# Norms summed ahead of the seventh superround's value products, and the flag ahead of the fold's split

## The chip, the cores and the metric

The kernel runs on one core of a Trainium2 chip. The metric is the device time of one launch in microseconds (us), the median of several runs. A second number is the span: from the first to the last instruction of one profiled execution. Engines: PE (TensorE, products), DVE (VectorE), ACT (ScalarE), POOL (GpSimd) and SP (SyncE, which here starts most DMAs).

## What is computed

Eight batches of 512 tokens with 256 features, 16 heads of 16. Each batch is scaled by a style, normalised, and goes through attention with demodulated weights; a skip matrix is added, and the result goes through a product with a matrix in 8-bit integers (each row of the left side has its own scale), added to the input:

```
x1   = layernorm(x * s1)
q,k  = heads(x1 @ Wq.T * q_dc), heads(x1 @ Wk.T * k_dc)
v    = x1 @ Wv.T * v_dc * s2
y    = (softmax(q k.T / 4) v) @ Ww.T * w_dc + (v @ Wu.T) * u_dc
out  = x + round_int8(y / scale_y) @ round_int8(rhs / scale_r) * scale_y * scale_r
```

The styles s1, s2 come from the batch's condition row, and the factors `*_dc` from the weights and styles.

## The kernel before

The work of a batch `t` is cut into eight superrounds (`i` = 0 to 7, written out in one loop on PE, L1407 to L1415). In each, PE makes the scores of one round (four heads against 128 keys and 512 queries), the products of the probabilities with the values for the two rounds before, the scores of the next round, and then a *fill*: a piece of other work of this or of neighbouring batches (`fill`, L1259). ACT takes the exponentials of the scores (L540). Fills use three work banks of PSUM in turn (`NW`); the lists in `step_fills` (L33) number the uses, and a piece claims its bank when the use three before it has been read (`claim`, L1036; the semaphore `work_freed`).

The exponentials are taken without subtracting the row's maximum where that is safe. To know it, the kernel bounds the scores of batch `a = t + 1` ahead of its start. POOL squares the high parts of queries and keys (L421); PE sums the squares by head (`norms`, L1127, four products); DVE takes the maximum over tokens (`largest_norms`, L686); PE turns the column of maxima into a row (`norms_transposed`, L1136); DVE multiplies, takes the maximum and compares it (`bound_flag`, L692), which gives a flag, 1 where it is safe. Three engines read the flag and branch on it: PE (`row_maxima`, L1142), SP (`load_shift`, L279), DVE (`row_shift`, L706). Where it is 1, each only raises semaphores; where it is 0, the row maxima are computed. The first scores of the next batch wait for what SP raises (`shift_loaded`, L1049). In this data the flag is 1.

Also ahead of the next batch, PE multiplies value and skip weights (`skip_matrix` on PE, L1104, called the *fold*), and DVE splits the result into a high and a low part (`skip_matrix` on DVE, L664, the *split*, L614 and L615). The next batch's first value products wait for the split (`fold_ready`, L1119).

Before the change the order around these pieces was: on PE, the fill of superround 6 is the fold and then the norm sums, that of superround 7 the turn of the maxima, the next batch's first value products (L1124), a transposition of the quantised output (L1213), and the branch. On DVE, in one fixed order written out in L993 to L1018: the low parts of queries and keys, the normalising of the next input, the output's second half (`add_skip(z, 1)`, L770), the normalising of the attention's result (L756), the scaling of an FFN product (L814, from the third batch on), the quantiser of the output's second half (`quantise(z, 1)`, L778 to L787, ending with `y_int`), then split, maximum, flag, and the first value rows.

```
                skip_matrix(a)
                largest_norms(a)
                bound_flag(a)
                v_and_skip(a, 0)
```

A *passage* is the step from batch t to batch t + 1; there are seven. The first (t = 0) has no output to quantise, the second (t = 1) no FFN product to scale.

Of the kernel before, what the change touches and what calls it, by code (L numbers as in the profile page):

```python
# [13 lines left out]
P = 128  # L14
# [18 lines left out]
def step_fills(t, last):  # L33

    a, z, y = t + 1, t - 1, t - 2
    if t == 0:
        return [[("row", 0, 0), ("row", 0, 1), ("v", t, 0), ("v", t, 1), ("v", t, 2)],
                [("v", t, 3), ("xt", a, 0), ("xt", a, 1)],
                [("rhs", 0, 0)],
                [("q", a, 0), ("k", a, 0)],  # L40
                [("q", a, 1), ("k", a, 1)],
                [("rhs", 0, 1)],
                [("fold", a, 0), ("norms", a, 0)],
                [("v", a, 0), ("rhs", 0, 2)]]
    if t == last:
        return [[("v", t, 1), ("v", t, 2)],
                [("v", t, 3), ("yqt", y, 1)],
                [("y", z, 0), ("ffn", y, 0), ("ffn", y, 1)],
                [("y", z, 1)],
                [("yqt", z, 0)],  # L50
                [("yqt", z, 1)],
                [("ffn", z, 0), ("ffn", z, 1)],
                [("y", t, 0), ("y", t, 1)]]
    ffn = [[("ffn", y, n)] if y >= 0 else [] for n in range(2)]
    return [[("v", t, 1), ("v", t, 2)],
            [("v", t, 3), ("xt", a, 0), ("xt", a, 1)] + ([("yqt", y, 1)] if y >= 0 else []),
            [("y", z, 0)] + ffn[0],
            [("q", a, 0), ("k", a, 0)],
            [("q", a, 1), ("k", a, 1)],
            [("y", z, 1)] + ffn[1],  # L60
            [("fold", a, 0), ("norms", a, 0)],
            [("v", a, 0), ("yqt", z, 0)]]


def adaln_ffn_kernel(nc, x, cond, wq, wk, wv, ww, wu, rhs, out):
    B, S, H = x.shape
# [37 lines left out]
    with ctx:  # L104
# [6 lines left out]
        ident = sb("ident", [P, P])  # L111
# [483 lines left out]
        def _(dve):  # L595
# [350 lines left out]
            for t in range(B):  # L946
# [60 lines left out]
                    right_integers()  # L1007
                if z >= 0:
                    quantise(z, 1)
                skip_matrix(a)  # L1010
                largest_norms(a)
                bound_flag(a)
                v_and_skip(a, 0)
                if t == 0:
                    right_scales()
# [16 lines left out]
        def _(pe):  # L1032
# [103 lines left out]
            def norms_transposed(a):  # L1136

                pe.wait_ge(norms_ready, a + 1)
                bank = work[:, USE[("norms", a, 0)] % NW, :]
                transpose(bank[0:1, 0:P], norm_max[:, :]).then_inc(work_ready, 1)  # L1140

            def row_maxima(a, uses_done):  # L1142
                pe.wait_ge(flag_ready, a + 1)
# [115 lines left out]
            def fill(t, i):  # L1259
# [46 lines left out]
                elif i == 6:  # L1306
                    if last:
                        int_product(z, 0)
                        int_product(z, 1)
                    else:  # L1310
                        skip_matrix(a)
                        norms(a)
                else:
                    if last:
                        last_output(t, 0, 0)
                        last_output(t, 1, 0)
                    else:
                        norms_transposed(a)
                        values(a, 0)
                        if first:  # L1320
                            right_scales()
                        else:
                            quantised_transposed(z, 0)
                        row_maxima(a, USES_BY[t])
# [82 lines left out]
            for t in range(B):  # L1407
                for i in range(SUPER):
                    r = t * ROUNDS + 2 * i
                    scores_of(r)  # L1410
                    if r > 0:
                        values_of(r - 2)
                        values_of(r - 1)
                    scores_of(r + 1)
                    fill(t, i)  # L1415
            values_of(B * ROUNDS - 2)
# [41 lines left out]
```

## Time and profile before

| what | value |
|---|---|
| device time, median of 3 runs | 442.47 us (442.47, 437.61, 443.26) |
| span of the profiled execution | 436.7 us; the page gives no device time of its own for it |
| busy share of PE, DVE, ACT, POOL | 94%, 65%, 68%, 25% |
| mean granted clock of TensorE | 0.976 of full speed |

How to read it: a busy share is the time in which an engine has an instruction in work, over the span. Weight loads of PE are counted apart and lie beside its products. One fp32 product can be recorded as two instructions. In the rows further down, a time is counted from the span's start, and what stands in brackets at a row's end is the engine's idle time ahead of it and what ended it.

### The profile page before, as it was taken

What the parts mean: (1) busy time and instruction counts of PE and PEld (TensorE: products, weight loads), DVE (VectorE), ACT (ScalarE), POOL (GpSimd) and SP (SyncE); (2) the same over time, 40 slices, a digit from 0 to 9 for tenths busy, and PEclk for the clock granted to TensorE, in tenths of its full rate; (3) what the DMA queues carried; (4) which work ended last, traced back from release to release, by engine and by line L of the source; (5) the groups of instructions that cost most, each with busy time, mean ns of one, the idle gap of its engine ahead of it and who ended that gap; (6) DMA issues with size and microseconds to landing.
All of it is one profiled execution on the core that took longest, in us unless ns stands there. A gap on an engine that the chain in (4) does not pass through costs nothing.

```text
span 436.7 us, 7394 instructions
## 1 busy us (share of the span) xinstructions
PE 409.7 (94%) x2544; PEld 219.2 (50%) x2544; DVE 285.2 (65%) x634; ACT 295.2 (68%) x341; POOL 107.2 (25%) x115
## 2 busy tenths in 40 slices
PE   8987989999999999999999999999999999999894
PEld 7874634345544455455444554445545445453363
DVE  7645467355974778667876688577875656547455
ACT  3524377868786687768776778768777778688711
POOL 7274204200321023400450034202350043003201
PEclk9886889999999999999999999999999999999999
DMA  5399127943599229923796239922892089602021
GB/s 156 117 138 129 23 99 109 132 58 96 82 128 135 75 65 134 156 68 96 124 133 138 96 71 132 182 56 77 136 147 89 36 113 137 139 2 97 2 98 48
DMA packets 29325, 44.18 MB, mean 101 GB/s; under 512 B 3880, under 2 KB 15144, under 8 KB 29256
## 3 DMA queue, kind: packets, MB, share of 16 engines
q1 hardware_dynamic: 27040, 38.31, 51.9%
q0 software_dynamic: 1040, 3.70, 2.7%
q10 hardware_dynamic: 1200, 1.59, 2.4%
q8 instruction: 25, 0.41, 0.4%
q14 instruction: 20, 0.16, 0.2%
HBM read 14.17 MB, written 4.25 MB: 42 GB/s over the span
## 4 chain that ended last, share of the span: by engine, by line
PE 80%; DVE 5%; DMA 5%; issue 4%; ACT 3%; SPq 2%; ACTq 0%; DVEq 0%
PE o_acc L1073 27%; PE scores L1059 19%; PE work L1101 10%; PE work L1124 9%; PE work L1184 6%; PE work L1112 3%; ACT probs L540 3%; DMA k_stack<-parts 2%; DMA y_q<-in_L_cond_k_weight_dram 1%; PE work L1227 1%; PE work L1034 1%; SPq L275 1%; SPq L282 1%; DMA x_res<-in_L_cond_u_weight_dram 1%; PE work L1199 1%
## 5 line engine op out<-in xcount | busy, mean ns | idle before, releaser
L540 ACT ACTIVATE probs<-scores 128x1024 f32<-128x1024 f32 x256 | 247.5, 1024 | 88.3 <-PE scores L1059 88.3
L1073 PE MATMUL o_acc<-probs,v_aug 128*32 128x512 f32 x1024 | 124.2, 603 | 0.0
L1059 PE MATMUL scores<-q_stack,k_stack 50*128 50x512 f32 x512 | 97.7, 454 | 14.2 <-SPq L284 7.1
L1059 PEld LDWEIGHTS scores<-q_stack,k_stack 50*128 50x128 f32 x512 | 40.1, 186 | 88.5 <-ACT probs L540 63.7
L1073 PEld LDWEIGHTS o_acc<-probs,v_aug 128*32 128x32 f32 x1024 | 26.8, 109 | 59.6 <-issue 57.2
L1124 PE MATMUL work<-vs_w,x_t 128*128 128x512 f32 x192 | 53.6, 424 | 0.0
L421 POOL TENSOR_TENSOR squares<-parts 128x512 bf16<-128x512 f32 x30 | 31.2, 1041 | 72.6 <-ACT parts L524 72.6
L379 POOL TENSOR_TENSOR rstd<-var_eps,half 128x4 f32<-128x4 f32 x8 | 8.3, 1039 | 147.8 <-DVE var_eps L633 145.4
L1124 PEld LDWEIGHTS work<-vs_w,x_t 128*128 128x128 f32 x192 | 36.4, 199 | 13.5 <-issue 6.1
L1101 PE MATMUL work<-x_t,qk_w 128*128 128x512 f32 x168 | 43.0, 404 | 0.0
L429 POOL TENSOR_TENSOR res<-res,x_res 128x512 f32<-128x512 f32 x15 | 19.1, 1279 | 78.5 <-DVEq L820 78.5
L1101 PEld LDWEIGHTS work<-x_t,qk_w 128*128 128x128 f32 x168 | 30.4, 188 | 11.8 <-issue 5.0
L677 DVE TENSOR_TENSOR v_aug<-work,rows 128x128 f32<-128x128 f32 x64 | 15.6, 286 | 27.5 <-PE work L1124 27.2
L733 DVE SCALAR_TENSOR_TENSOR den<-o_acc,in_half,den 128x512 f32<-128x512 f32 x16 | 12.0, 751 | 28.2 <-PE o_acc L1073 26.7
L1184 PE MATMUL work<-w_demod,o_n 128*128 128x256 f32 x112 | 27.9, 392 | 0.0
L1184 PEld LDWEIGHTS work<-w_demod,o_n 128*128 128x128 f32 x112 | 20.1, 189 | 7.3 <-issue 5.1
L770 DVE TENSOR_TENSOR y_q<-work,skip 128x512 f32<-128x512 f32 x16 | 11.0, 687 | 12.6 <-PE work L1184 11.5
L405 POOL TENSOR_SCALAR wv_scaled<-wv_nat,cols 128x256 f32<-128x256 f32 x16 | 14.6, 924 | 15.8 <-DVEq L668 15.7
L621 DVE TENSOR_TENSOR x_sb<-x_sb,rows 128x1024 f32<-128x1024 f32 x7 | 8.6, 1226 | 15.0 <-DMA rows<-in_cond_dram 13.2
L1112 PE MATMUL work<-wu_t,wv_scaled 128*128 128x256 f32 x64 | 15.9, 391 | 0.0
L814 DVE SCALAR_TENSOR_TENSOR res<-work,y_scale,rhs_scale_row 128x256 f32<-128x256 f32 x28 | 12.2, 479 | 5.1 <-PE work L1227 3.6
L524 ACT ACTIVATE parts<-work 128x512 fp32r<-128x512 f32 x14 | 8.4, 597 | 9.9 <-PE work L1101 9.9
(161 smaller groups left out, 454.4 us busy)
## 6 DMA issues: line engine op xcount, KB each, us to landing
q_stack<-parts SPq DMA_DIRECT2D x96, 128.0 KB, 6.2
k_stack<-parts SPq DMA_DIRECT2D x88, 128.0 KB, 8.1
x_res<-in_x_dram SPq DMA_DIRECT2D x8, 512.0 KB, 5.6
x_sb<-in_x_dram SPq DMA_DIRECT2D x7, 512.0 KB, 5.0
out_dram<-res POOLq DMA_DIRECT2D x7, 512.0 KB, 10.3
rows<-rows_dram SPq DMA_DIRECT2D x7, 384.0 KB, 4.0
rows<-in_cond_dram SPq DMA_DIRECT2D x8, 128.0 KB, 4.9
k_stack<-parts ACTq DMA_DIRECT2D x8, 128.0 KB, 9.4
```

Of the source, the lines that this page charges most:

```text
L405: last = nc.gpsimd.tensor_scalar(wv_scaled[:, c, :], wv_nat[:, c, :], cols[:, a, 2 + c:3 + c], None, ALU.mult)
L421: nc.gpsimd.tensor_tensor(squares[:, n, :], parts[:, n, 0, :], parts[:, n, 0, :], ALU.mult).then_inc(squares_ready, 1)
L429: nc.gpsimd.tensor_tensor(res[:, two, :], res[:, two, :], x_res[:, two, :], ALU.add).then_inc(res_added, 1)
L540: nc.scalar.activation(probs[:, r % RING, pair:pair + 2, :], scores[:, pair:pair + 2, :], ACT.Exp).then_inc(exp_done, 1)
L677: nc.vector.tensor_tensor(v_aug[:, k, :, e * D:(e + 1) * D].rearrange("p (n e j) d -> p n e j d", e=2, j=4)[:, :, e, :, :], both[:, 0:H].r ...
L814: last = nc.vector.scalar_tensor_tensor(res[:, q, :], bank[:, k * H:(k + 1) * H], y_scale[:, z % 2, q:q + 1], rhs_scale_row[:, :], ALU.mul ...
L1059: last = nc.tensor.matmul(scores[:, 2 * (u % 2) + e, :], k_stack[top:top + ROWS, t % 2, head, kt * P:(kt + 1) * P], q_stack[top:top + ROWS ...
L1073: last = nc.tensor.matmul(o_acc[DV * j:DV * (j + 1), :], v_aug[:, kt, 4 * g + j, :], probs[:, r % RING, 2 * (j % 2) + j // 2, :], start=(k ...
L1101: last = nc.tensor.matmul(bank, lhs, right, start=(n == 0), stop=(n == len(operands) - 1))
L1112: last = nc.tensor.matmul(bank[:, hc * H:(hc + 1) * H], wv_scaled[:, c, hc * P:(hc + 1) * P], wu_t[:, c, :], start=(c == 0), stop=(c == HC ...
L1124: last = nc.tensor.matmul(bank, lhs, right, start=(n == 0), stop=(n == len(operands) - 1))
L1184: last = nc.tensor.matmul(bank[:, k * H:(k + 1) * H], o_n[:, c, tok], w_demod[:, z % 2, c, :], start=(c == 0), stop=(c == HC - 1))
```

## The change

Three things are done, for the passages (t = 0 to 6):

- On PE the norm sums move from the end of superround 6's fill to a place between its first scores and its value products. The turn of the maxima moves from the start of superround 7's fill to a place behind superround 6's value products, ahead of its second scores. The fold stays the fill of superround 6, now alone.
- The turn is written as a plain product with the identity instead of a transpose (also in the prologue).
- On DVE the maximum and the flag move ahead of the split. In the numbering of the work banks, norms and fold change places.

```
@@ -40,7 +40,7 @@
                 [("q", a, 0), ("k", a, 0)],
                 [("q", a, 1), ("k", a, 1)],
                 [("rhs", 0, 1)],
-                [("fold", a, 0), ("norms", a, 0)],
+                [("norms", a, 0), ("fold", a, 0)],
                 [("v", a, 0), ("rhs", 0, 2)]]
     if t == last:
         return [[("v", t, 1), ("v", t, 2)],
@@ -58,7 +58,7 @@
             [("q", a, 0), ("k", a, 0)],
             [("q", a, 1), ("k", a, 1)],
             [("y", z, 1)] + ffn[1],
-            [("fold", a, 0), ("norms", a, 0)],
+            [("norms", a, 0), ("fold", a, 0)],
             [("v", a, 0), ("yqt", z, 0)]]
 
 
@@ -1007,9 +1007,9 @@
                     right_integers()
                 if z >= 0:
                     quantise(z, 1)
-                skip_matrix(a)
                 largest_norms(a)
                 bound_flag(a)
+                skip_matrix(a)
                 v_and_skip(a, 0)
                 if t == 0:
                     right_scales()
@@ -1137,7 +1137,8 @@
 
                 pe.wait_ge(norms_ready, a + 1)
                 bank = work[:, USE[("norms", a, 0)] % NW, :]
-                transpose(bank[0:1, 0:P], norm_max[:, :]).then_inc(work_ready, 1)
+                nc.tensor.matmul(bank[0:1, 0:P], norm_max[:, :], ident[:, :], start=True, stop=True
+                                 ).then_inc(work_ready, 1)
 
             def row_maxima(a, uses_done):
                 pe.wait_ge(flag_ready, a + 1)
@@ -1309,13 +1310,11 @@
                         int_product(z, 1)
                     else:
                         skip_matrix(a)
-                        norms(a)
                 else:
                     if last:
                         last_output(t, 0, 0)
                         last_output(t, 1, 0)
                     else:
-                        norms_transposed(a)
                         values(a, 0)
                         if first:
                             right_scales()
@@ -1408,9 +1407,13 @@
                 for i in range(SUPER):
                     r = t * ROUNDS + 2 * i
                     scores_of(r)
+                    if i == 6 and t < B - 1:
+                        norms(t + 1)
                     if r > 0:
                         values_of(r - 2)
                         values_of(r - 1)
+                    if i == 6 and t < B - 1:
+                        norms_transposed(t + 1)
                     scores_of(r + 1)
                     fill(t, i)
             values_of(B * ROUNDS - 2)
```

PE, the third batch: from the end of superround 5 over superrounds 6 and 7 to the branch. L1059 are scores, L1073 the products with the values, L1112 the fold, L1132 the norm sums, L1034 with `norm_max` the turn. Before:

```order
L1059 MATMUL scores<-q_stack,k_stack 128x512 x4
L1073 MATMUL o_acc<-probs,v_aug 32x512 x8
L1059 MATMUL scores<-q_stack,k_stack 128x512 x4
L1112 MATMUL work<-wu_t,wv_scaled 128x256 x4
L1132 MATMUL work<-squares,head_ones 32x512 x4
L1059 MATMUL scores<-q_stack,k_stack 128x512 x4
L1073 MATMUL o_acc<-probs,v_aug 32x512 x8
L1059 MATMUL scores<-q_stack,k_stack 128x512 x4
L1034 MATMUL work<-ident,norm_max 1x128
L1124 MATMUL work<-vs_w,x_t 128x512 x6
L1213 MATMUL work<-ident_b,y_int 128x128 x4
L1145 TENSOR_LOAD flag
```

With the change (L1140 is the turn; the lines behind it have moved by one):

```order
L1059 MATMUL scores<-q_stack,k_stack 128x512 x4
L1132 MATMUL work<-squares,head_ones 32x512 x4
L1073 MATMUL o_acc<-probs,v_aug 32x512 x8
L1140 MATMUL work<-ident,norm_max 1x128
L1059 MATMUL scores<-q_stack,k_stack 128x512 x4
L1112 MATMUL work<-wu_t,wv_scaled 128x256 x4
L1059 MATMUL scores<-q_stack,k_stack 128x512 x4
L1073 MATMUL o_acc<-probs,v_aug 32x512 x8
L1059 MATMUL scores<-q_stack,k_stack 128x512 x4
L1124 MATMUL work<-vs_w,x_t 128x512 x6
L1214 MATMUL work<-ident_b,y_int 128x128 x4
L1146 TENSOR_LOAD flag
```

The norm sums went ahead of the first value products, the turn from behind the fourth scores to ahead of the second scores.

DVE in the same batch, the end of its order: L783 and L787 end the quantiser, L614 and L615 are the split, L689 is the maximum, L703 the flag. Before:

```order
L783 TENSOR_SCALAR y_q<-y_q,y_inv 128x256 x2
L787 TENSOR_SCALAR y_int<-y_q 128x512
L614 CAST vs_w<-work 128x2x256
L615 TENSOR_TENSOR vs_w<-work,vs_w 128x2x256
L689 TENSOR_REDUCE norm_max<-work 128x1
L694 COPY norm_row<-work 1x128
L697 TENSOR_TENSOR norm_prod<-norm_row 1x16
L699 TENSOR_REDUCE bound<-norm_prod 1x1
L703 TENSOR_SCALAR flag<-bound 1x1
```

With the change:

```order
L783 TENSOR_SCALAR y_q<-y_q,y_inv 128x256 x2
L787 TENSOR_SCALAR y_int<-y_q 128x512
L689 TENSOR_REDUCE norm_max<-work 128x1
L694 COPY norm_row<-work 1x128
L697 TENSOR_TENSOR norm_prod<-norm_row 1x16
L699 TENSOR_REDUCE bound<-norm_prod 1x1
L703 TENSOR_SCALAR flag<-bound 1x1
L614 CAST vs_w<-work 128x2x256
L615 TENSOR_TENSOR vs_w<-work,vs_w 128x2x256
```

The five instructions from the maximum to the flag went from behind the split to ahead of it; the quantiser still stands ahead of both.

## Rows read from the trace of the kernel before

**Rows 1.** The page: busy time of the engines, and the granted clock in 40 slices.

```profile
PE 409.7 (94%) x2544; PEld 219.2 (50%) x2544; DVE 285.2 (65%) x634; ACT 295.2 (68%) x341; POOL 107.2 (25%) x115
...
PEclk9886889999999999999999999999999999999999
```

**Rows 2.** The list of waits: us in total, times, longest us.

```profile
PE scores L1059 <- SPq L284: 7.1, 7, 1.1
```

**Rows 3.** Timeline of PE at the fifth passage: start us, us, instructions [idle before].

```profile
268.30 1.92 PE L1073 MATMUL o_acc<-probs,v_aug 128*32 128x512 f32 x16
270.16 0.73 PE L1059 MATMUL scores<-q_stack,k_stack 50*128 50x512 f32 x4
...
272.75 0.40 PE L1132 MATMUL work<-squares,head_ones 128*32 128x512 bf16 x4
273.07 0.87 PE L1059 MATMUL scores<-q_stack,k_stack 50*128 50x512 f32 x4
...
276.39 0.27 PE L1034 MATMUL work<-ident,norm_max 128*1 128x128 f32 x1
276.42 1.65 PE L1124 MATMUL work<-vs_w,x_t 128*128 128x512 f32 x6
277.91 0.40 PE L1213 MATMUL work<-ident_b,y_int 128*128 128x128 bf16 x4
279.35 0.73 PE L1059 MATMUL scores<-q_stack,k_stack 50*128 50x512 f32 x4 [1.05 <-SPq L284]
```

**Rows 4.** Timeline of DVE at the fifth passage.

```profile
267.31 0.69 DVE L770 TENSOR_TENSOR y_q<-work,skip 128x512 f32<-128x512 f32 x1 [0.50 <-PE work L1184]
...
272.05 0.83 DVE L787 TENSOR_SCALAR y_int<-y_q 128x512 bf16<-128x512 f32 x1
272.85 0.69 DVE L614 CAST vs_w<-work 128x512 fp32r<-128x512 f32 x1
...
274.52 0.69 DVE L689 TENSOR_REDUCE norm_max<-work 128x1 f32<-128x512 f32 x1 [0.25 <-DVE vs_w L615]
```

**Rows 5.** PE's sequencer at the fifth passage: ns min/median/max, first and last start.

```profile
L1040 PEldq EVENT_SEMAPHORE  x1: 51/51/51, 275.7 to 275.7; - x1
...
L1145 PEldq TENSOR_LOAD <-flag x1: 305/305/305, 277.8 to 277.8; - x1
...
L1051 PEldq EVENT_SEMAPHORE  x1: 51/51/51, 279.1 to 279.1; - x1
```

**Rows 6.** Timeline of DVE and of PE in the prologue.

```profile
30.52 0.68 DVE L689 TENSOR_REDUCE norm_max<-work 128x1 f32<-128x512 f32 x1
...
31.25 0.27 PE L1034 MATMUL work<-ident,norm_max 128*1 128x128 f32 x1 [1.46 <-DVE norm_max L689]
```

**Rows 7.** Timeline of DVE and of PE at the second passage.

```profile
128.65 0.43 DVE L787 TENSOR_SCALAR y_int<-y_q 128x512 bf16<-128x512 f32 x1
...
127.36 0.73 PE L1059 MATMUL scores<-q_stack,k_stack 50*128 50x512 f32 x4
```

**Rows 8.** Timeline of DVE and of PE at the first passage.

```profile
77.97 0.68 DVE L839 TENSOR_SCALAR rhs_q<-work 128x512 bf16<-128x512 f32 x1
...
79.07 1.92 PE L1073 MATMUL o_acc<-probs,v_aug 128*32 128x512 f32 x16
```

**Rows 9.** Timeline of PE, the clock keepers ahead of the prologue's norm sums.

```profile
27.82 1.50 PE L1339 MATMUL work<-ident,ones 128*128 128x128 f32 x12
```

**Rows 10.** PE in the first batch; then stretches: us, PE, PEld, DVE, ACT, POOL busy, PEclk.

```profile
60.30 3.02 PE L1073 MATMUL o_acc<-probs,v_aug 128*32 128x512 f32 x16
63.25 1.22 PE L1059 MATMUL scores<-q_stack,k_stack 50*128 50x512 f32 x4
...
37.10:47.30 10.20, 9.85 (x22) 6.20 (x21) 5.51 (x18) 2.47 (x3) 4.27 (x5) 0.50 0.89 108
57.90:61.00 3.10, 1.64 (x13) 0.66 (x16) 0.94 (x1) 3.10 (x5) 0.00 (x0) 1.00 0.43 150
61.00:64.40 3.40, 3.40 (x16) 0.72 (x8) 3.03 (x12) 0.96 (x2) 0.86 (x1) 0.50 0.01 2
```

More of the change, by code:

```diff
@@ L42, in step_fills @@
                 [("rhs", 0, 1)],
-                [("fold", a, 0), ("norms", a, 0)],
+                [("norms", a, 0), ("fold", a, 0)],
                 [("v", a, 0), ("rhs", 0, 2)]]
@@ L60, in step_fills @@
             [("y", z, 1)] + ffn[1],
-            [("fold", a, 0), ("norms", a, 0)],
+            [("norms", a, 0), ("fold", a, 0)],
             [("v", a, 0), ("yqt", z, 0)]]
@@ L1009, in _ @@
                     quantise(z, 1)
-                skip_matrix(a)
                 largest_norms(a)
                 bound_flag(a)
+                skip_matrix(a)
                 v_and_skip(a, 0)
@@ L1139, in norms_transposed @@
                 bank = work[:, USE[("norms", a, 0)] % NW, :]
-                transpose(bank[0:1, 0:P], norm_max[:, :]).then_inc(work_ready, 1)
+                nc.tensor.matmul(bank[0:1, 0:P], norm_max[:, :], ident[:, :], start=True, stop=True
+                                 ).then_inc(work_ready, 1)
             def row_maxima(a, uses_done):
@@ L1311, in fill @@
                         skip_matrix(a)
-                        norms(a)
                 else:
@@ L1317, in fill @@
                     else:
-                        norms_transposed(a)
                         values(a, 0)
@@ L1410, in _ @@
                     scores_of(r)
+                    if i == 6 and t < B - 1:
+                        norms(t + 1)
                     if r > 0:
@@ L1413, in _ @@
                         values_of(r - 1)
+                    if i == 6 and t < B - 1:
+                        norms_transposed(t + 1)
                     scores_of(r + 1)
```

## The prediction

> **What bounds the kernel now.** I read the shares of the engines first. TensorE (PE) is busy for 94% of the span and no other engine for more than 68% [rows 1], so this kernel lives on PE's queue, and a microsecond in which PE stands still in the middle of a batch is a microsecond of the whole. Next came the list of waits. In all seven passages from one batch to the next, PE sits idle ahead of the first scores, 7.1 us in total, and the list puts it down to SyncE's branch on the flag [rows 2]. Last came the timeline of PE and of VectorE (DVE) around one such passage, the fifth, which the reader should follow row by row, as the whole sum is made there [rows 3, 4].
>
> PE runs gapless through the seventh superround: scores, the value products at 268.30, scores at 270.16, the fold, the four norm sums at 272.75, the next superround's scores at 273.07. It stops only at 277.91 + 0.40 = 278.31, until 279.35: the idle 1.05 [rows 3]. DVE meanwhile is busy in an almost closed chain that starts at 267.31, when PE has delivered the output's second half: addition, normalising, the FFN product's scaling, the quantiser, whose last instruction starts at 272.05, and the fold's split at 272.85. The maximum of the norms starts only at 274.52 [rows 4], and its turn is made by PE at 276.39, in the eighth superround [rows 3]. So the flag is late because it stands behind the split and behind that turn.
>
> **Part 1: the boundary gap goes.** The flag is now worked out some 3 us earlier. Does that remove the gap? PE's sequencer reads the flag itself, at 277.8, right after the flag is written, and the branch leads it to the next batch's first wait at 279.1: 1.3 us of its own [rows 5]. That would stay if the sequencer came late. It doesn't: it passed the last claim of a work bank at 275.7 [rows 5], while the array started the products behind that claim only at 277.91 [rows 3]. It is 2.2 us ahead, so with the flag ready its 1.3 us lie under the array's work. I take the whole gap: **-7.1 us** [rows 2]. Bounds: 0 and -7.1.
>
> **Part 2: the new wait.** PE now sums the norms before the value products and turns their maximum straight behind them, ahead of the second scores. The turn waits for DVE's maximum, and DVE's order puts that behind the whole quantiser of the output's second half, which is unchanged. Everything behind the waiting turn on PE is held up: the second scores, the fold, and with the scores ScalarE's exponentials. Nothing on PE can pass it: the order is fixed in the program.
>
> The fifth passage: PE would reach the turn at 270.16 + 0.32 = 270.48 (the four sums take 273.07 - 272.75 = 0.32 and now stand ahead) [rows 3]. DVE's maximum can start where the split started, 272.85, and takes 0.69 [rows 4]: 273.54. In the prologue, where PE waited for just this maximum, the turn started 31.25 - (30.52 + 0.68) = 0.05 behind it [rows 6]. So 273.59, and the stall is 273.59 - 270.48 = **3.11 us**. The third to the seventh passage have these rows at the same distances, to within 0.02: five times, 15.6. In the second passage there is no FFN product to scale yet and the chain is shorter: the quantiser ends at 128.65 + 0.43 = 129.08, the maximum 0.69 + 0.05 later at 129.82, against PE at 127.36 + 0.32 = 127.68 [rows 7]: 2.14. In the first there is no quantiser; DVE is through at 77.97 + 0.68 = 78.65, before PE's value products start at 79.07 [rows 8], and the maximum hides under those 1.92 us: nothing. Sum **+17.7 us**. DVE loses nothing by it: the split waits for the fold, which comes later too, and the value products of the next batch that wait for the split stand a superround behind.
>
> **Part 3: small change.** The turn is no longer a transpose but a plain float32 product of 128 columns. The trace before has such products as clock keepers: the six ahead of the prologue's norms (L1394) are twelve records, so two each, and the twelve took 1.50 [rows 9], 0.25 for one product. The transpose delayed what followed by 276.42 - 276.39 = 0.03 [rows 3]. Seven times 0.22: **+1.5 us**. Bounds: 0 (half a dozen hidden in the drain of the products before) and 1.8 (0.25 each). The norm sums no longer stand between fold and scores, and ScalarE's copies of the accumulator (behind which those scores waited, 0.87 where 0.73 is usual [rows 3]) are long done after a stall: 7 x 0.14 = **-1.0 us**; bounds 0 and -1.0. The norm sums themselves only move: 0. Their inputs are ready: the key's low part, which frees the bank, stands ahead of the row of 267.31 on DVE. SyncE takes its branch earlier and then waits for the exponentials as before; GpSimd's scaling of the next weights starts later with the split, a whole batch before it is used: 0.
>
> So far 17.7 + 1.5 - 1.0 - 7.1 = **+11.1 us**.
>
> **Part 4: the clock.** PE has not stood still for 3 us in the steady part before, where its granted clock is full [rows 1]. The nearest row is early in the first batch: from 57.9 to 61.0 PE was busy for only 1.64 of 3.10 us, and from 61.0 to 64.4 the granted clock was 0.50, that is 1.2 GHz instead of 2.4 [rows 10]. The value products then took 3.02 instead of 1.92 and the scores 1.22 instead of 0.73 [rows 3, 10]: 1.59 us lost. Against it: PE idles for about 1.05 us at the passages [rows 2, 3], and the clock holds there [rows 1]. A stall of 3.11 is as long as the whole stretch from 57.9 on, with nothing in it. I charge one such fall to each of the five long stalls and none to that of 2.14: 5 x 1.59 = **+8.0 us**. Bounds: 0 and 6 x 1.59 = 9.5; longer falls are a rival.
>
> The Trainium skill (TensorE: Matmul & The Clock Gate, Why this matters for your kernels) warns of idle gaps between bursts of products, after which the clock is back at its lower level. By that rule each long stall pays (+19.1 in all); by the passages' rows alone none would (+11.1). No run before shows a stall of this length in the steady part.
>
> **Sum.** 11.1 + 8.0 = **+19.1 us**. The profiled execution has a span of 436.7; the fastest of the three runs shown is 437.61, 0.9 above it, so the profile is of that kind, and with the change it would read some 456.7. The median is 442.47, and the mean of the three is 441.1. What separates the runs isn't in the trace, so I add the sum to the mean: 441.1 + 19.1 = 460.2, **460 us**.
>
> **The rivals.**
> *Stall without a fall of the clock.* For it: the gaps of 1.05 at the passages, behind which the clock held [rows 1, 2]. 441.1 + 11.1 = 452.2. Chance 0.15.
> *The clock stays down longer.* From 37.1 to 47.3 it was at 0.50 for 10.2 us in a row [rows 10], three times 3.4. Then each stall pays 3 x 1.59 = 4.8, five of them 23.9: 441.1 + 11.1 + 23.9 = 476.1. Against it: behind the stall come the fold and full products, as from 61.0 on, when it was back after 3.4. Chance 0.05.
> *The gap stays.* If PE's sequencer does not run ahead over the new wait, its 1.3 us of branch stay at each passage and the flag's earliness is worth nothing: 460.2 + 7.1 = 467.3, the change not doing what its name says. Against it: the 2.2 us of lead [rows 3, 5]. Chance 0.07.
> *Not slower: the maximum comes in time.* The point that decides is DVE's backlog behind the output's second addition. A passage saves 1.05 + 0.14 - 0.22 = 0.97; once the stall is under that, the change pays. For that the quantiser must be through by about 270.7 in the fifth passage instead of 272.85, 2.1 us earlier. For it: in the second passage the quantiser's last instruction took 0.43 instead of 0.83 [rows 4, 7], so such rows can be shorter, and the first passage has no stall at all. Against it: the second passage, a microsecond shorter, still stalls. With no stall: 441.1 - 7.1 - 1.0 + 1.5 = 434.5, less than 2% under the median. Chance 0.05.
>
> **How the numbers follow.** The forecast itself has 0.68, its own range 455 to 466 (fastest run to slowest, with the clock's bounds). The range reaches down towards the case without falls (452.2, or 448.7 on the fastest run) and up past the case in which the gap stays: 450 to 470. Outside lie the long falls, the case without stall and tails, about 0.18. The bound of what a measurement of this kernel tells from no change is 2%, 8.8 us: 433.6 to 451.3. Slower by more: 0.90. Within: most of the case without stall (0.03) and a third of that without falls (0.05): 0.08. Faster by more: 0.02.
>
> **What would show it.** In the profile after, PE's row of the turn (L1140) has an idle of about 3.1 in the last five passages, 2.1 in the second and none in the first, released by DVE's maximum; the idle ahead of the scores at the passages is gone; the granted clock shows falls to 0.50 behind the long stalls, with value products or folds of nearly double length. Wrong in part 2, and with it in sign, if DVE's maximum ends before the value products; wrong in part 1 if the scores still wait at the passages; wrong in part 4 if the clock row stays full or stays low for more than one such stretch.

## The result and the profile after

The changed kernel takes 461.63 us (median of four runs, 457.88 to 464.61), the kernel before 442.87 (four runs beside them, 437.61 to 444.58). The ratio is 1.0434, with a 95% interval of 1.0339 to 1.053: slower, by 18.8 us, where 460 was forecast. One thing has to be known to read these numbers: executions of either kernel fall into two groups some 5 to 6 us apart (before 437 to 439 and 441 to 445, with the change 457.9 to 459.1 and 464.2 to 464.6), mostly because PE sometimes stops for instructions that are fetched too late (experiment 8). Group against group the change costs 20 to 21 us.

The page of the profile after, an execution of 464.61 us: the span, the engines' busy time, and the granted clock in 40 slices.

```profile
span 462.8 us, 7410 instructions
...
PE 421.2 (91%) x2552; PEld 222.6 (48%) x2552; DVE 285.0 (62%) x634; ACT 295.6 (64%) x341; POOL 107.5 (23%) x115
...
PEclk9987989989989999799989999899989999899999
```

The span rose by 26.1 us (436.7 before), PE's busy time by 11.5 [rows 1]. So over half of the loss is time in which PE stands still, and the rest is PE working longer on almost the same instructions. The clock's row says why: it was 9 from the eighth slice on, and now has an 8 or 7 about every fourth.

The list of waits (total, times, longest):

```profile
PEld o_acc L1073 <- issue: 62.5, 178, 4.2
...
PE work L1140 <- DVE norm_max L689: 19.1, 7, 3.1
```

The wait on SyncE's branch [rows 2] is gone from the list, all 7.1 us. In its place PE's turn waits for DVE's maximum. One of the seven waits, 1.46, is the prologue's and was there before [rows 6]; the other six are 17.7 us. The first row is of the weight loads; "issue" means that they waited for nothing that the profile knows. Its longest, 4.2, is the stop at the fetch, of which more below.

The fifth passage, PE and then DVE, to be laid beside [rows 3, 4]:

```profile
283.43 0.40 PE L1132 MATMUL work<-squares,head_ones 128*32 128x512 bf16 x4
283.65 1.89 PE L1073 MATMUL o_acc<-probs,v_aug 128*32 128x512 f32 x16
288.65 0.38 PE L1140 MATMUL work<-ident,norm_max 128*1 128x128 f32 x2 [3.11 <-DVE norm_max L689]
288.96 0.73 PE L1059 MATMUL scores<-q_stack,k_stack 50*128 50x512 f32 x4
289.62 3.02 PE L1112 MATMUL work<-wu_t,wv_scaled 128*128 128x256 f32 x8
292.57 1.22 PE L1059 MATMUL scores<-q_stack,k_stack 50*128 50x512 f32 x4
...
298.12 0.73 PE L1059 MATMUL scores<-q_stack,k_stack 50*128 50x512 f32 x4
```

```profile
287.17 0.83 DVE L787 TENSOR_SCALAR y_int<-y_q 128x512 bf16<-128x512 f32 x1
287.92 0.68 DVE L689 TENSOR_REDUCE norm_max<-work 128x1 f32<-128x512 f32 x1
...
292.68 0.69 DVE L614 CAST vs_w<-work 128x512 fp32r<-128x512 f32 x1 [2.66 <-PE work L1112]
```

PE is through with the value products at about 285.5 and turns the maxima only at 288.65, 3.11 later. DVE is the one it waits for: the quantiser ends in the row of 287.17, the maximum follows it and ends at 287.92 + 0.68 = 288.60, 0.05 ahead of the turn. At the end of the passage the scores of the next batch start at 298.12, straight behind the transposition of the output, without an idle entry; before, there were 1.05 us [rows 3].

Stretches behind the stalls of the second, the third and the fifth passage: length, busy time of PE, PEld, DVE, ACT, POOL, granted clock, DMA share, GB/s.

```profile
133.40:136.80 3.40, 3.40 (x10) 2.05 (x11) 0.74 (x4) 1.94 (x2) 0.00 (x0) 0.50 1.07 128
184.60:191.50 6.90, 6.83 (x22) 3.80 (x26) 2.07 (x7) 2.56 (x3) 0.67 (x1) 0.51 1.09 137
288.60:290.40 1.80, 1.75 (x10) 1.08 (x11) 0.74 (x4) 0.90 (x1) 0.65 (x1) 1.00 1.12 141
290.40:293.90 3.50, 3.50 (x14) 1.93 (x16) 1.19 (x2) 1.53 (x3) 0.00 (x0) 0.51 1.10 140
293.90:297.30 3.40, 3.40 (x24) 1.42 (x21) 0.20 (x1) 2.59 (x4) 1.83 (x2) 1.00 0.63 167
```

Behind each the clock is at 0.50, the level of 1.2 GHz. The fifth passage shows the usual course: full for the first 1.8 us of work, half for 3.4, full again. In the third passage it was half for 6.9 us. From the turn to the next batch's scores the fifth passage took 298.12 - 288.65 = 9.47 us; experiment 5 has the same work without a fall in 286.42 - 278.49 = 7.93. The falls behind the six stalls, taken so, cost 1.5 in five passages and 3.05 in the third, 10.8 us in all.

Last, PE at the start of the second batch:

```profile
88.41 1.05 PE L1073 MATMUL o_acc<-probs,v_aug 128*32 128x512 f32 x5
92.78 3.43 PE L1073 MATMUL o_acc<-probs,v_aug 128*32 128x512 f32 x11 [3.32 <-issue]
96.14 0.73 PE L1059 MATMUL scores<-q_stack,k_stack 50*128 50x512 f32 x4
```

The value products of 1.9 us stand still in their middle for 3.32, with nothing to wait for that the profile knows, and then run at half clock. From 88.41 to 96.14 are 7.73 us for work that is usually done in 1.85: 5.9 us, which the profile of before did not have.

So the two profiles differ by: stalls +17.7, gap -7.1, clock behind the stalls +10.8, the stop +5.9, the turn and the scores about +1; the sum is 28.3, the spans differ by 26.1. Of the 2.2 us too many, 1.6 lie in the first 65 us: scores that start at 67.40 before start at 65.76 after, and up to there the profile after has 6.8 us less at half clock (13.6 against 20.4).

The fifth batch, from its first scores to those of the sixth, has neither the start nor the stop in it: 279.35 - 231.77 = 47.58 us before, 298.12 - 246.89 = 51.23 after. The 3.65 are the stall of 3.11, the fall of the clock with 1.54, the turn with 0.28 and the scores with -0.14, less the gap of 1.05: 3.74.

### The profile page after: what moved, and what is told of

It reads as the page before. It is cut to its first block, busy times and chain, and to the rows that moved or that the text cites. A ratio compares the mean times of both kernels' runs of the same rounds, so it can differ in the third digit from the quotient of the medians.

```text
span 462.8 us, 7410 instructions
## 1 busy us (share of the span) xinstructions
PE 421.2 (91%) x2552; PEld 222.6 (48%) x2552; DVE 285.0 (62%) x634; ACT 295.6 (64%) x341; POOL 107.5 (23%) x115
## 3 DMA queue, kind: packets, MB, share of 16 engines
q10 hardware_dynamic: 1200, 1.59, 2.3%
## 4 chain that ended last, share of the span: by engine, by line
PE 78%; DVE 12%; issue 3%; ACT 3%; DMA 2%; SPq 1%; DVEq 0%; POOL 0%; POOLq 0%
PE o_acc L1073 24%; PE scores L1059 17%; PE work L1124 11%; PE work L1101 9%; PE work L1185 5%; PE work L1112 4%; ACT probs L540 3%; DMA k_stack<-parts 2%; PE work L1338 1%; DVE res L814 1%; DVE y_q L770 1%; DVE amax L778 1%; DVE o_n L756 1%; DVE y_int L787 1%; SPq L275 1%
## 5 line engine op out<-in xcount | busy, mean ns | idle before, releaser
L1073 PE MATMUL o_acc<-probs,v_aug 128*32 128x512 f32 x1024 | 127.1, 609 | 3.3 <-issue 3.3
L1059 PE MATMUL scores<-q_stack,k_stack 50*128 50x512 f32 x512 | 99.7, 463 | 7.0 <-ACT probs L540 6.0
L1059 PEld LDWEIGHTS scores<-q_stack,k_stack 50*128 50x128 f32 x512 | 40.5, 191 | 78.7 <-ACT probs L540 56.0
L1073 PEld LDWEIGHTS o_acc<-probs,v_aug 128*32 128x32 f32 x1024 | 27.7, 111 | 65.9 <-issue 62.5
L1101 PEld LDWEIGHTS work<-x_t,qk_w 128*128 128x128 f32 x168 | 30.4, 188 | 11.5 <-issue 4.8
L1112 PE MATMUL work<-wu_t,wv_scaled 128*128 128x256 f32 x64 | 22.8, 517 | 0.0
L1140 PE MATMUL work<-ident,norm_max 128*1 128x128 f32 x16 | 3.4, 302 | 19.1 <-DVE norm_max L689 19.1
L770 DVE TENSOR_TENSOR y_q<-work,skip 128x512 f32<-128x512 f32 x16 | 11.0, 687 | 12.6 <-PE work L1185 11.5
L1112 PEld LDWEIGHTS work<-wu_t,wv_scaled 128*128 128x128 f32 x64 | 15.3, 251 | 6.0 <-issue 3.4
(161 smaller groups left out, 458.9 us busy)
```

The costliest lines, as they stand in the source:

```text
L770: link(nc.vector.tensor_tensor(y_q[:, two, :], bank.rearrange("p (k o) -> p k o", k=2), skip[:, z % 2, two, :], ALU.add))
L1059: last = nc.tensor.matmul(scores[:, 2 * (u % 2) + e, :], k_stack[top:top + ROWS, t % 2, head, kt * P:(kt + 1) * P], q_stack[top:top + ROWS ...
L1073: last = nc.tensor.matmul(o_acc[DV * j:DV * (j + 1), :], v_aug[:, kt, 4 * g + j, :], probs[:, r % RING, 2 * (j % 2) + j // 2, :], start=(k ...
L1101: last = nc.tensor.matmul(bank, lhs, right, start=(n == 0), stop=(n == len(operands) - 1))
L1112: last = nc.tensor.matmul(bank[:, hc * H:(hc + 1) * H], wv_scaled[:, c, hc * P:(hc + 1) * P], wu_t[:, c, :], start=(c == 0), stop=(c == HC ...
```

## The experiments

**1. The flag ahead of the quantiser.** If the stall is DVE's backlog and nothing else, another order on DVE takes it away with PE's order untouched:

```
+                largest_norms(a)
+                bound_flag(a)
                 if z >= 0:
                     quantise(z, 1)
-                largest_norms(a)
-                bound_flag(a)
                 skip_matrix(a)
```

> The changed kernel, with DVE's maximum and flag moved ahead of the quantiser of the output's second half; PE's order is that of the change. Theory (the stall is DVE's backlog): DVE's maximum starts some 3 us earlier, the stall of 3.1 falls to under 0.5 at each passage, the granted clock stays full behind it, the idle ahead of the scores at the passages stays gone, and the split comes so late that the value products may wait up to 0.5 us: a sum of -7.1 - 1.0 + 1.8 + 7 x 0.5 at most, 435 to 440 us, ratio 0.98 to 1.0 to before. Rival (PE's turn in this place costs by itself, whatever DVE does, by the plain product or by the sequencer): the time stays over 455. Rival (the boundary gap is not worth its 7 us): 443 to 447.

Measured: 438.37 us beside 442.17 (ratio 0.9963, 0.988 to 1.0047); the two groups are 432.2 to 433.2 and 438 to 441.5, against 435.3 to 438.6 and 441.5 to 445.2. PE and DVE at the fifth passage:

```profile
264.67 1.89 PE L1073 MATMUL o_acc<-probs,v_aug 128*32 128x512 f32 x16
266.76 0.38 PE L1140 MATMUL work<-ident,norm_max 128*1 128x128 f32 x2 [0.20 <-DVE norm_max L689]
...
274.35 0.40 PE L1214 MATMUL work<-ident_b,y_int 128*128 128x128 bf16 x4
274.68 0.73 PE L1059 MATMUL scores<-q_stack,k_stack 50*128 50x512 f32 x4
```

```profile
264.90 0.87 DVE L814 SCALAR_TENSOR_TENSOR res<-work,y_scale,rhs_scale_row 128x256 f32<-128x256 f32 x2
266.02 0.69 DVE L689 TENSOR_REDUCE norm_max<-work 128x1 f32<-128x512 f32 x1 [0.24 <-DVE res L814]
...
267.99 0.14 DVE L703 TENSOR_SCALAR flag<-bound 1x1 int32<-1x1 f32 x1
```

The maximum now follows the FFN product's scaling, PE idles 0.20 ahead of the turn, the flag is written at 267.99, the gap stays gone (274.35, then 274.68), and the clock does not fall anywhere from 61.5 to 430 us. The time is where the theory had it, far from the one rival's 455, and under the 443 to 447 of the other, by which the gap is not worth its 7 us. The 0.5 us allowed for the value products weren't needed: the split is through at 272.36, they start at 272.84. The ratio of the medians alone would not tell this kernel from that of before; the profiles do: the fifth batch takes 46.78 us here and 47.58 before.

**2. The turn one superround later.** PE makes the turn behind the eighth superround's first scores, DVE's order is maximum, split, flag, and the work banks are numbered as before the change.

```
                     if i == 6 and t < B - 1:
                         norms(t + 1)
+                    if i == 7 and t < B - 1:
+                        norms_transposed(t + 1)
                     if r > 0:
                         values_of(r - 2)
                         values_of(r - 1)
-                    if i == 6 and t < B - 1:
-                        norms_transposed(t + 1)
...
                 largest_norms(a)
-                bound_flag(a)
                 skip_matrix(a)
+                bound_flag(a)
```

> Norm sums as in the change; the turn stands behind the first scores of the eighth superround, and DVE's order is maximum, split, flag. Theory: the maximum (ready about 3.1 us behind the first value products' end) now has the second scores and the fold to hide under, so no stall over 0.2; the flag is ready about 1 us before PE's sequencer needs it, so the gap ahead of the next batch's scores is gone too: -7.1 - 1.0 + 1.8, some 435 to 437 us, ratio 0.98 to 0.99. Rival (the flag is still too late for the sequencer): a gap of 0.3 to 0.8 remains and the time is within 1% of before. Rival (early norm sums cost by themselves): slower than before.

Measured: 438.73 (ratio 0.9945, 0.9882 to 1.0009), groups 432.9 to 434.6 and 438.6 to 441.5. PE at the fifth passage:

```profile
276.68 0.27 PE L1140 MATMUL work<-ident,norm_max 128*1 128x128 f32 x1
276.69 0.63 PE L1073 MATMUL o_acc<-probs,v_aug 128*32 128x512 f32 x3
...
280.88 0.40 PE L1214 MATMUL work<-ident_b,y_int 128*128 128x128 bf16 x4
281.21 0.73 PE L1059 MATMUL scores<-q_stack,k_stack 50*128 50x512 f32 x4
```

No idle ahead of the turn, none ahead of the scores at 281.21. Its flag is written some 2.5 us ahead of those scores, and that is early enough, so the theory holds for the stall and the gap. The median misses its 435 to 437 by 2 us, with seven of twelve runs in the upper group. The early norm sums cost next to nothing: the fifth batch takes 46.85 us, against 46.78 in experiment 1. What costs is a turn that asks for the maximum before DVE can have it.

**3. PE kept at work in the stall.** Twelve plain products into a free bank ahead of the turn (eight in the second passage), so that PE waits as long but does not idle.

```
                     if i == 6 and t < B - 1:
+                        if t > 0:
+                            keep_clock(claim("fold", t + 1, 0), 8 if t == 1 else 12)
                         norms_transposed(t + 1)
```

> The changed kernel, with 12 plain products into the fold's bank (8 in the second passage, none in the first) ahead of the waiting turn; they fill the stall and end before it does, so the wait keeps its length. Theory (idling brings the clock down, and that is the second part of the loss): no half clock behind the stalls, some 11 us less than the changed kernel, 449 to 453 us. Rival (the clock falls for another reason, or its falls cost nothing on the path): 459 to 464. Rival (the products delay the turn): over 464.

Measured: one run at 449.33, three at 458.1 to 458.9, beside 442.17 for before. The forecast of 449 to 453 met one run of four, and the others are nearer to the rival's 459, so the time alone settles nothing. The profile (of a run at 458.94) does. PE at the fifth passage:

```profile
283.35 2.94 PE L1338 MATMUL work<-ident,ones 128*128 128x128 f32 x24
286.52 0.38 PE L1140 MATMUL work<-ident,norm_max 128*1 128x128 f32 x2 [0.23 <-DVE norm_max L689]
...
287.50 1.99 PE L1112 MATMUL work<-wu_t,wv_scaled 128*128 128x256 f32 x8
...
294.44 0.73 PE L1059 MATMUL scores<-q_stack,k_stack 50*128 50x512 f32 x4
```

The fillers end just before the turn, the idle left is 0.23, and the fold behind takes 1.99 instead of 3.02. From the turn to the next batch's scores it is 294.44 - 286.52 = 7.92 us, against 9.47 with the change. In this profile the clock does not fall behind any of the six stalls, and the fifth batch takes 49.68 us where the change takes 51.23, though the turn comes no earlier. So it is idling that brings the clock down, and a fall costs 1.55. The profiled run also has two stops at a fetch (3.04 and 1.04 us idle), with a fall of the clock beside the first, and 20.4 us at half clock ahead of 65 us (13.6 in the profile after), which hides part of the gain in its time; whether the run at 449.33 was without them can't be said, as it has no profile.

**4. The kernel before, again.** No edit.

> The kernel before, once more, for a second profile. Its runs lie near 437.6 and near 443 to 444.6. Theory: the 6 us between them are a stop of PE of about 3.3 us at an instruction fetch, seen in the profile of the changed kernel in the second batch, with the fall of the clock behind it (1.6 us); a profile of an execution near 443 shows such a stop, one near 437.6 none. Rival: the two groups differ by the clock's falls in the first 65 us, and no stop is seen in either. Ratio 1.0 either way.

Measured: 436.92, 438.22, 442.46, 444.55. The profiled execution was the one at 436.92: no stop, and the clock's falls ahead of 65 us are fewer than in the first profile of before (6.8 us at half instead of 10.2 in the longest). That fits the theory, but says nothing of a run at 443; experiment 8 has such a run.

**5. The maximum inside the quantiser.** A stall of half the size: DVE's maximum stands behind the quantiser's reciprocal, ahead of its last three instructions.

```
                 link(nc.vector.reciprocal(y_inv[:, two], scale))
+                if between is not None:
+                    largest_norms(between)
```

> The changed kernel, with DVE's maximum between the quantiser's reciprocal and its last three instructions; the flag stays behind the quantiser. Theory: the maximum starts 1.45 us earlier than in the changed kernel (62 + 83 hundredths of the two steps it passes), so the five long stalls are 1.6 to 1.7 us and the second passage's about 1.1. If the clock falls behind stalls of 1.6 as it did behind 2.12, the time is 442 + 1.8 + 6 to 9 = 450 to 453; if it holds, 442 + 1.8 = 442 to 446. Rival (the stall does not follow DVE's order one to one): stalls over 2.5.

Measured: 447.76 (442.71 to 450.68; ratio 1.0095, 1.0 to 1.019), in groups of 442.7 to 445.2 and 450.3 to 450.7. PE at the fifth passage:

```profile
278.49 0.38 PE L1143 MATMUL work<-ident,norm_max 128*1 128x128 f32 x2 [1.72 <-DVE norm_max L689]
278.80 0.73 PE L1062 MATMUL scores<-q_stack,k_stack 50*128 50x512 f32 x4
...
286.42 0.73 PE L1062 MATMUL scores<-q_stack,k_stack 50*128 50x512 f32 x4
```

The stalls are 1.72 in four passages, 1.98 in the last and 1.13 in the second: at the upper end of the forecast but for the last, so the stall follows DVE's order. In the last DVE itself idles 0.30 ahead of the maximum, which no other passage has. Behind four of the five long ones the clock held, and the passage from turn to scores took 7.93 us; behind that of 1.98 it fell to 0.50 for 3.4 us. The time lies with the branch of the forecast in which the clock mostly holds (442 to 446, plus the groups).

**6. The turn as a transpose.** The changed kernel with this one part undone.

```
-                nc.tensor.matmul(bank[0:1, 0:P], norm_max[:, :], ident[:, :], start=True, stop=True
-                                 ).then_inc(work_ready, 1)
+                transpose(bank[0:1, 0:P], norm_max[:, :]).then_inc(work_ready, 1)
```

> The changed kernel, with the turn as a transpose again (one part undone). Theory: the second scores start 0.03 to 0.1 us behind the turn instead of 0.31; the time is 1 to 2 us less, which one look can't show. Rival: the delay of 0.31 comes from waking up behind a stall and not from the plain product, and stays.

Measured: one run, 460.78 us. PE at the first passage, where nothing stalls, and at the fifth:

```profile
78.01 0.27 PE L1034 MATMUL work<-ident,norm_max 128*1 128x128 f32 x1
78.21 0.73 PE L1059 MATMUL scores<-q_stack,k_stack 50*128 50x512 f32 x4
...
284.99 0.27 PE L1034 MATMUL work<-ident,norm_max 128*1 128x128 f32 x1 [3.10 <-DVE norm_max L689]
285.19 0.73 PE L1059 MATMUL scores<-q_stack,k_stack 50*128 50x512 f32 x4
```

The scores start 0.20 behind the turn, against 0.31 with the plain product. So 0.11 is the plain product's. The rival, that waking up behind a stall makes the rest, does not hold: in the first passage, without a stall, it is the same 0.20, and with the plain product 0.31 there too. The 0.17 over the 0.03 of before [rows 3] come with the new place, ahead of scores instead of value products; why, no run here shows.

**7. No branch on PE.** The kernel before without PE's load of the flag, its branch and the branch's 68 products. PE still waits for the flag, other than the expectation has it; the path for large scores is left out.

```
                 pe.wait_ge(flag_ready, a + 1)
                 pe.sem_inc(spare, 1)
-                small = pe.value_load(flag[0:1, 0:1], min_val=0, max_val=1)
-                with pe.If(small == 1):
-                    pe.sem_inc(m_ready, M_USES)
-                with pe.Else():
...
+                pe.sem_inc(m_ready, M_USES)
                 pe.nop()
```

> The kernel before, without PE's wait for the flag, its load of it, the branch, and the 64 products and 4 transposes of the branch that is never taken in this data (so the path for large scores is left out; SyncE and DVE still branch). Theory (the gap ahead of the scores is PE's own load and branch, 1.3 us, and not SyncE's): the gap shrinks from 1.05 to about 0.3 to 0.4, where SyncE's semaphore comes; some 5 us less, 436 to 439. Rival (the gap is SyncE's, as the list of waits has it): it stays at 1.0 to 1.1 and the time is the same. Second question: the stop of PE of some 3 us at the start of the second batch, with an instruction fetch beside it, seen in two kernels. If it comes from jumping over the branch's 68 products, it is gone from every run here and all times lie in one group; if not, two groups some 5 us apart remain.

Measured: 433.37 (432.88 to 437.98; ratio 0.9878, 0.9804 to 0.9952). PE at the fifth passage (L1193 is the output's transposition):

```profile
274.27 0.40 PE L1193 MATMUL work<-ident_b,y_int 128*128 128x128 bf16 x4
275.06 0.73 PE L1059 MATMUL scores<-q_stack,k_stack 50*128 50x512 f32 x4 [0.39 <-SPq L284]
```

The gap is 0.39 instead of 1.05. So the wait that the list puts down to SyncE [rows 2] was for the larger part PE's own load and branch, 0.66 of 1.05, as the sequencer's rows had it [rows 5]. The time is under the 436 to 439 that were forecast, as seven gaps shortened by 0.66 come off runs without the stop. On the second question three of the four runs lie within 0.9 us, and the profile, of one of these, has no stop. The fourth, at 437.98, has no profile, but the lowest mean clock (0.965 against 0.980 to 0.984): some 30 us at half clock instead of 14 to 17, by an estimate from the mean. At 1.5 us for 3.4, as behind the stalls, that alone is more than its 4 to 5 us, so it needs no stop.

**8. The kernel before, one more profile.**

> The kernel before, one more profile. If this execution takes over 441 us, its profile shows a stop of PE of about 3 us at the start of the second batch (near 90 us) with a fall of the clock behind it, where the two profiles at 436.9 and about 438 show none. Rival: no such stop at over 441, and the clock's falls ahead of 65 us differ.

Measured: 444.01 us. PE at the start of the second batch:

```profile
90.14 1.06 PE L1073 MATMUL o_acc<-probs,v_aug 128*32 128x512 f32 x7
93.86 2.28 PE L1073 MATMUL o_acc<-probs,v_aug 128*32 128x512 f32 x9 [2.66 <-issue]
96.07 1.22 PE L1059 MATMUL scores<-q_stack,k_stack 50*128 50x512 f32 x4
```

There is the stop in the kernel before, 2.66 us idle and the rest at half clock: 5.9 us from 90.14 to 96.07 for work of 1.9. The theory of experiment 4 holds: this second batch takes 51.40 us, against 46.60 in the first profile of before and 46.62 in that of experiment 4.

That the stop is a fetch can be read from the DMA queues. Queue 8 brings blocks of 16 KB of instructions; these are PE's, as of the two queues for instructions it alone has fewer blocks without PE's branch (20 against 25). Its row in the first profile of before, which has no stop, from 70 us to the second batch's first value products at 90.6; then its row in this profile, from 90.1 to 93.9 (blocks, MB, share):

```profile
q8 instruction: 1, 0.02, 0.5%
```

```profile
q8 instruction: 1, 0.02, 3.0%
```

In this profile queue 8 has no row from 70 to 90.1. All thirteen profiles agree: the seven without this stop have one block between 70 us and those value products, the six with it have none. In these the block starts 0.7 to 1.3 us behind the start of the value products, takes 1.7 to 1.8 us, and PE goes on 1.25 to 1.46 us behind its end. So in the profiled runs of the upper group the block comes too late. The Trainium skill (Runtime: NRT & Kernel Launch, Instruction fetch mechanics) says that fetching ahead runs in sequence, and that a taken branch whose target has not been fetched stops the engine until it is. The rows agree in part: the stop stands in the first value products behind the jump over the 68 products at the first passage, and without jump and products (experiments 7, 10, 11) no profile has it. But of seven such jumps only the first brings it, and whether the jump does it, or how the code lies in the blocks, which the removal changed too, no run here shows. Nor does one show why it comes in some executions only.

**9. The version to keep.** Experiment 1 with the turn as a transpose.

> The kernel with the flag ahead of the quantiser (run e1), with the turn as a transpose again: the version that should beat both kernels. Theory: some 7 x 0.1 us under run e1, so 431.5 to 432.5 where PE does not stop at the instruction fetch and 437 to 439 where it does; against the kernel before some 5 to 6 us less in either group, a ratio of 0.985 to 0.99. Rival (the gain of run e1 was chance): ratio 0.995 to 1.0.

Measured: 433.24 (429.85 to 439.35) beside 442.56: ratio 0.9796, 0.9709 to 0.9882. It is the fastest version that keeps the path for large scores. The interval reaches into the forecast of 0.985 to 0.99; to judge by the times, four of the six runs were without the stop, of the eleven of before only four, so some of the ratio is luck. Without the stop the runs are 429.9 to 433.7 against 437.2 to 437.7. The fifth batch takes 46.66 us, 0.92 less than before; seven times that is 6.4 us, or 1.5%.

**10. Experiment 1 without PE's branch** (edit as in 7; the path for large scores is left out).

> Run e1 without PE's load of the flag, branch and the branch's 68 products (the path for large scores left out, as in run e7). Theory (the gap ahead of the scores is hidden whole by the earlier flag, so taking the branch away gives nothing more at the passages, and only the stop at the second batch's start goes): all times near those of run e1 without the stop, 431.5 to 433.5, within 1.5 of run e7. Rival (PE's branch still costs something that the early flag doesn't hide): under 430.

Measured: 433.92 (432.07 to 435.98; ratio 0.9824, 0.9739 to 0.9908), against 433.37 for experiment 7. That is 0.4 over the upper end of the forecast. The early flag had hidden the branch whole, as the fifth batch shows: 46.77 us here, 46.78 with the branch (experiment 1). The profile, of the run at 435.98, has no stop; in its last batch the clock fell twice for 3.4 us, and that batch took 65.2 us instead of the 62.2 of experiment 1.

**11. The change without PE's branch** (edit as in 7, again without that path).

> The changed kernel without PE's load of the flag, branch and the branch's 68 products. Against run e7 (the kernel before, likewise: 433.4) this shows the change's price without the stop: stalls 17.7, the turn and its waking some 2, the scores' wait -1.0, what was left of the gap -2.7, and the clock's falls 9 to 11, together +25 to +27, so 458 to 461, all in one group. Rival (part of the loss is owed to the branch or the stop): under 455.

Measured: 459.53 (457.39 to 460.97; ratio 1.0416, 1.0325 to 1.0506), 26.2 us over experiment 7, where 25 to 27 were forecast, and all runs within 3.6 us. The wait in its profile:

```profile
PE work L1140 <- DVE norm_max L689: 19.1, 7, 3.1
```

It is the same 19.1 as with the change. In this profile the clock did not fall behind the stall of 2.12 in the second passage, and fell behind the five of 3.1. The fifth batch takes 51.26 us, against 46.91 in experiment 7. The change's price is its stalls and the clock, and the branch is not needed for it.

## Why the prediction was right, and where it was not

*The new wait (part 2), +17.7.* Measured 17.7: 2.12, 3.14 and four times 3.10 to 3.11, each within 0.03 of the forecast, and none in the first passage. Shown by experiments 1 and 5, in which the stall fell to 0.20 and to 1.72 as DVE's maximum moved under an unchanged order on PE, and by experiment 2, in which it went as the turn moved.

*The boundary gap (part 1), -7.1.* Measured -7.1. The argument that decided it, PE's sequencer being 2.2 us ahead of the array, held, and experiment 7 shows the other half of it: most of the gap was PE's own branch, not SyncE's semaphore.

*The clock (part 4), +8.0.* The mechanism was right, the size too small: 10.8. A fall cost about what was charged, 1.5 for 1.59. The step that failed is "I charge one such fall to each of the five long stalls and none to that of 2.14". The stall of 2.12 brought a fall in two profiles (the change, experiment 6) and none in a third (experiment 11), and one of the long falls was twice as long. The passages' old gaps of 1.05, behind which the clock held, did not tell of the long stalls, and it held as well behind stalls of 1.72 (experiment 5) in four cases of four. The rule of the Trainium skill weighed there (TensorE: Matmul & The Clock Gate, Why this matters for your kernels), that long gaps of idling cost the clock, came nearer; but the gaps that it warns of are longer than those of 1.98 and 2.12 behind which the clock fell here, and there the measurement decides.

*The small terms (part 3).* The turn cost 0.28 a passage, not 0.22, and not for the reason given: only 0.11 is the plain product's, and the rest comes with the place (experiment 6). The term of the scores (-1.0) had the right size where the clock was full at that place, 0.73 in experiment 3; with the change the clock is down there in all five long passages, and they take 1.22, which is part of the 1.5 of each fall.

*The sum.* +19.1 forecast; 20 to 21 measured group against group, 18.8 by the medians. 461.63 lies 1.4 above the 460.2 of the sum, which is nearer than the clock's missing 2.8 us would let it be. Some of that is luck, as which executions a median of four holds moves it by some 5 us. The prediction said that what separates the runs isn't in the trace; another profile of the same kernel has it (experiment 8). It also took 0.9 us for what lies around the span; it is 1.8 (464.61 against 462.8).

*The rivals.* The gap did not stay, the clock did not stay high, and not once was it down for 10 us behind a stall (6.8 at most). The rival on the other side, a maximum in time, had 434.5, that is 6.6 under its base of 441.1. Experiment 1 makes it true: 0.80 us a batch, some 5.6 over seven, though its median of 438.37 is higher, as eight of its twelve runs lie in the upper group.

## What to carry to other kernels

Before an instruction that waits is moved forward on the engine that bounds the kernel, look up in the order of the other engine what stands ahead of its releaser: here the consumer moved up, and the producer stayed behind 5.5 us of other work on DVE, which ends with the quantiser [rows 4]. A stall of the bounding engine costs its length and on TensorE can cost more by the clock: here 1.5 us a fall, behind most stalls of 2 us and all of 3.1, together 10.8 on 17.7. And where a wait is put down to a semaphore, read the waiting engine's own sequencer rows first: 0.66 of the 1.05 us of the gap that the change was to remove were PE's own branch. Where runs fall into groups, compare one batch of the steady part in the profiles: its length tells 0.1 us, which the medians hide.

## What the runs showed of the hardware

- PE stops for about 3 us (2.66 to 3.32 idle) at the start of the second batch in some executions, in the kernel before (experiment 8) as in the changed one, where a block of its instructions comes late. With the fall of the clock beside it that makes 4.8 to 5.9 us, about what separates the two groups of runs. Without the jumped-over code no profile has it (experiments 7, 10 and 11).
- The clock fell to 0.50 behind all stalls of 3.1 us (fifteen passages in three profiles), behind two of three of 2.12, behind one of 1.98, and behind none of four of 1.72. It was down for 3.4 us mostly and 6.8 once in each of two profiles.
- It can fall without a stall: in the last batch, where PE idles for 0.3 to 0.7 us at a time ahead of its scores, it fell for 3.4 us in four profiles of thirteen (experiments 4, 5 and 8 once, 10 twice).
